# A linear-attention tail whose VK states are folded into the projection weights, with denominators of four blocks made side by side

## What was changed

The masked state is transposed (`turn`) and multiplied into the projection weights (`fold`), once per state, which gives `FOLDED[w][b]`; `project` then works on the divided q by these weights, and the numerator matmuls of `attend` are gone. The K sums become a 128x32 matrix (16 of its columns are heads). `denominators(a)` makes the denominators of the four blocks of one group w (two images, two halves) by four matmuls with 32 output rows each, side by side in one PSUM bank; Ln and Exp run once on that bank; `spread(i)` brings each 32-row quarter back to 128 rows by a matmul of 32 rows with a 0/1 matrix; VectorE multiplies q in place. The row stores of q of n = 2 (`store_q(8)` to `store_q(11)`) go between the gathers of n = 4 instead of behind them. The places in `after` and `LAST` change. The diff, cut to its core:

```diff
-        DEN = (arena[:, 18944:18944 + HALF], arena[:, 19456:19456 + HALF])
+        DEN = arena[:, 18944:18944 + HALF]
+        VKM = tuple(arena[:, 19456 + P * i:19456 + P * i + P] for i in range(2))
+        VKT = tuple(arena[:, 19712 + P * i:19712 + P * i + P] for i in range(2))
+        KSUM = view(arena, 4912, 6, 32)
...
-        VKS = [t.rearrange("p (i c) -> p i c", c=P) for t in (win_rest[:, 0:2 * P], win_rest[:, 2 * P:], DTW[:, 0:2 * P], DTW[:, 2 * P:])]
-        cst = sb("cst", [P, 4, P])
-        GRP8, ONES, IDENT, MASK = (cst[:, i, :] for i in range(4))
+        FOLDED = ((win_rest[:, 0:C], win_rest[:, C:]), (view(mid, 0, 4, C)[:, 0], view(mid, 0, 4, C)[:, 1]),
+                  (DTW[:, 0:C], DTW[:, C:]), (view(mid, 0, 4, C)[:, 2], view(mid, 0, 4, C)[:, 3]))
+        cst = sb("cst", [P, 5, P])
+        GRP8, ONES, IDENT, MASK, SPREAD = (cst[:, i, :] for i in range(5))
...
-        def attend_pair(u):
-
-            return (3, 0)[u % 2] if u < 8 else 3 if u == 8 else (1, 2, 3)[(u - 9) % 3]
-
-        def attended(u):
-            p, k, b, c = u // 8, u // 4 % 2, u // 2 % 2, u % 2
-            return b, p + 2 * k, c
+        def group_of(s):
+
+            return s % 2, s // 4 + s // 2 % 2 * 2
 
         def projected(v):
             return v // 8, v // 4 % 2, v // 2 % 2, v % 2
 
+        def project_bank(v):
+
+            return bank(0, v % 2) if v < 8 else bank(1 + v // 2 % 2, v % 2)
+
+        def spread_bank(a, b, c):
+
+            return bank(3, c) if a == 3 and b == 0 else bank(0, c)
+
         def after(n, j):
 
-            steps = {(0, 0): [("raw", 6)], (0, 1): [("qkv", 7)], (0, 2): [("raw", 7)], (0, 3): [("qkv", 8)],
+            steps = {(0, 0): [("fold", 1), ("raw", 6)], (0, 1): [("qkv", 7)], (0, 2): [("raw", 7)], (0, 3): [("qkv", 8)],
                      (1, 0): [("raw", 8)], (1, 1): [("qkv", 9)], (1, 2): [("raw", 9)], (1, 3): [("qkv", 10)],
-                     (2, 1): [("states", 2), ("qkv", 11)], (2, 2): [("states", 3)],
-                     (4, 0): [("attend", 0), ("attend", 1)], (4, 1): [("attend", 2), ("attend", 3)],
-                     (4, 2): [("attend", 4), ("attend", 5)], (4, 3): [("attend", 6), ("attend", 7), ("states", 4)],
-                     (5, 0): [("project", 0), ("project", 1), ("states", 5)], (5, 1): [("states", 6), ("attend", 8)],
-                     (5, 2): [("project", 2), ("project", 3), ("states", 7)], (5, 3): [("project", 4), ("project", 5)]}
+                     (2, 1): [("states", 2), ("qkv", 11)], (2, 2): [("states", 3), ("turn", 2)], (2, 3): [("fold", 2), ("turn", 3), ("den", 0)],
+                     (3, 0): [("fold", 3), ("states", 4), ("spread", 0)], (3, 1): [("states", 5), ("turn", 4), ("spread", 1)],
+                     (3, 2): [("fold", 4), ("turn", 5), ("den", 1)], (3, 3): [("fold", 5), ("spread", 2)],
+                     (4, 0): [("spread", 3)], (4, 1): [("den", 2)], (4, 2): [("spread", 4)], (4, 3): [("spread", 5)],
+                     (5, 0): [("project", 0), ("project", 1)], (5, 1): [("states", 6), ("project", 2)],
+                     (5, 2): [("states", 7), ("turn", 6), ("project", 3)], (5, 3): [("fold", 6), ("turn", 7), ("project", 4)]}
             return steps.get((n, j), [])
 
-        LAST = [("attend", 9), ("attend", 10), ("project", 6), ("project", 7), ("attend", 11), ("attend", 12), ("attend", 13),
-                ("project", 8), ("project", 9), ("attend", 14), ("project", 10), ("project", 11), ("attend", 15)] + [("project", v) for v in range(12, 16)]
+        LAST = [("fold", 7), ("project", 5), ("project", 6), ("project", 7), ("den", 3), ("begin", 8), ("begin", 9), ("begin", 10), ("begin", 11),
+                ("spread", 6), ("spread", 7)] + [("end", v) for v in range(8, 12)] + [("project", v) for v in range(12, 16)]
...
             for n in range(2, QT):
                 one, two = MADE.index((n, 0)), MADE.index((n, 1))
+                if n == 4:
+                    store_q(2 * CHUNKS)
                 take_patches(one, 0)
                 take_patches(two, 0)
+                if n == 4:
+                    store_q(2 * CHUNKS + 1)
                 load_taps(n)
                 if n < 5:
                     store_patches(n * 2 + 3)
+                if n == 4:
+                    store_q(2 * CHUNKS + 2)
                 take_patches(one, 1)
                 take_patches(two, 1)
                 if n < 4:
                     store_patches(n * 2 + 4)
                 if n == 4:
-                    for j in range(CHUNKS):
-                        store_q(2 * CHUNKS + j)
+                    store_q(2 * CHUNKS + 3)
...
-            def reciprocal(u):
-
-                act.wait_ge(S["nd_ps"], 2 * u + 2)
-                if u >= 2:
-                    act.wait_ge(S["o_rd"], u - 1)
-                act.activation(DEN[u % 2], bank(attend_pair(u), 1), ACT.Ln, bias=EPSA[:, :]).then_inc(S["den_ln"], 1)
-                act.wait_ge(S["den_ln"], u + 1)
-                act.activation(DEN[u % 2], DEN[u % 2], ACT.Exp, scale=-1.0).then_inc(S["den_rd"], 1)
+            def turned(s):
+
+                act.wait_ge(S["vt_ps"], s + 1)
+                if s >= 2:
+                    act.wait_ge(S["gw_ps"], s - 1)
+                act.activation(VKT[s % 2], bank(3, s % 2)[:, C:C + P], ACT.Copy).then_inc(S["vt_rd"], 1)
+
+            def folded(s):
+
+                b, w = group_of(s)
+                act.wait_ge(S["gw_ps"], s + 1)
+                if w % 2:
+                    act.wait_ge(S["qkv_ps"], B * QT)
+                act.activation(FOLDED[w][b], bank(3, s % 2)[:, 0:C], ACT.Copy).then_inc(S["gw_rd"], 1)
+
+            def reciprocal(a):
+
+                act.wait_ge(S["den_ps"], a + 1)
+                if a:
+                    act.wait_ge(S["bc_ps"], 2 * a)
+                act.activation(DEN, bank(0, 0), ACT.Ln, bias=EPSA[:, :]).then_inc(S["den_ln"], 1)
+                act.wait_ge(S["den_ln"], a + 1)
+                act.activation(DEN, DEN, ACT.Exp, scale=-1.0).then_inc(S["den_rd"], 1)
...
-                elif s == 4 or s == 5:
-                    pe.wait_ge(S["o_rd"], 7)
-                elif s == 7:
-                    pe.wait_ge(S["o_rd"], 9)
                 if s >= 2:
-                    pe.wait_ge(S["vks_rd"], 2 * (s - 1))
-                    pe.wait_ge(S["ks_rd"], s - 1)
+                    pe.wait_ge(S["gw_rd"], s - 1)
                 for j in range(BLK):
                     mm = pe.matmul(bank(3, s % 2)[:, 0:P + 1], KT[:, b, k, j, :], VT[:, b, k, j, :], start=(j == 0), stop=(j == BLK - 1))
                 mm.then_inc(S["vk_ps"], 1)
 
-            def attend(u):
-
-                b, w, c = attended(u)
-                pe.wait_ge(S["vks_rd"], 2 * (u // 2) + 2)
-                if u == 8:
-                    pe.wait_ge(S["vks_rd"], 14)
-                    pe.wait_ge(S["ks_rd"], 7)
-                elif u == 0:
-                    pe.wait_ge(S["vks_rd"], 8)
-                    pe.wait_ge(S["ks_rd"], 4)
-                elif u == 9:
-                    pe.wait_ge(S["cv_rd"], CHUNKS * QT)
-                elif u == 10:
-                    pe.wait_ge(S["kv_rd"], len(PIXEL_USES))
-                elif u == 11:
-                    pe.wait_ge(S["vks_rd"], 16)
-                    pe.wait_ge(S["ks_rd"], 8)
-                elif 2 <= u < 8:
-                    pe.wait_ge(S["o_rd"], u - 1)
-                elif u >= 12:
-                    pe.wait_ge(S["o_rd"], u - 2)
-                if u == 1:
+            def turn(s):
+
+                pe.wait_ge(S["vkm_rd"], s + 1)
+                pe.transpose(bank(3, s % 2)[:, C:C + P], VKM[s % 2], IDENT).then_inc(S["vt_ps"], 1)
+
+            def fold(s):
+
+                b, w = group_of(s)
+                pe.wait_ge(S["vt_rd"], s + 1)
+                pe.wait_ge(S["ks_rd"], s + 1)
+                pe.wait_ge(S["wpr_rd"], 1)
+                pe.matmul(bank(3, s % 2)[:, 0:C], VKT[s % 2], WPR[:, w, :], start=True, stop=True).then_inc(S["gw_ps"], 1)
+
+            def denominators(a):
+
+                w = a // 2 + a % 2 * 2
+                pe.wait_ge(S["ksum_rd"], 2 * a + 2)
+                if a == 0:
                     pe.wait_ge(S["pad_rd"], 4 * B * QT)
+                else:
+                    pe.wait_ge(S["o_rd"], 4 * a)
+                if a == 3:
+                    pe.wait_ge(S["pr_rd"], 8)
                 if w < 2:
-                    pe.wait_ge(S["q_rd"], 8 * w + 4 * b + 4)
+                    pe.wait_ge(S["q_rd"], 8 * w + 8)
                 else:
                     for slot in range(3):
                         pe.wait_ge(ld_q[slot], stored(slot, CHUNKS * (3 * (w - 2) + 3)))
-                for k in range(2):
-                    mm = pe.matmul(bank(attend_pair(u), k), VKS[u // 2 % 4][:, k, :], QR[b][:, w, c * HALF:(c + 1) * HALF], start=True, stop=True)
-                    mm.then_inc(S["nd_ps"], 1)
-
-            def project(v):
+                for b in range(B):
+                    for c in range(2):
```

(107 more changed lines are left out.)

## The computation

```python
qkv = einsum('bchw,oc->bohw', x, qkv_w)                # 768 channels
agg = grouped_1x1(depthwise_5x5(qkv, dw_w), pw_w)      # 768 channels
t = concatenate([qkv, agg], axis=1).reshape(B, -1, 3 * 8, N)   # N = 1024 pixels
q, k, v = relu(t[:, :, :8]), relu(t[:, :, 8:16]), t[:, :, 16:]
v = concatenate([v, ones], axis=2)
vk = einsum('bhdn,bhen->bhde', v, k)
out = einsum('bhde,bhen->bhdn', vk, q)
out = out[:, :, :-1] / (out[:, :, -1:] + 1e-15)
out = einsum('bchw,oc->bohw', out, proj_w)             # 512 -> 256 channels
x = x + out * inv + (bn_beta - bn_mean * inv)          # inv = bn_gamma / sqrt(bn_var + eps)
```

## Baseline

| | us |
|---|---|
| median of 3 runs | 752.98 (748.43 to 754.15) |
| time of the profiled execution | 746.26 |
| span of the profiled execution | 744.5 |
| TensorE matmuls busy | 665.7 (89%) |
| VectorE busy | 484.9 (65%) |
| ScalarE busy | 411.2 (55%) |
| GpSimd busy | 376.7 (51%) |
| granted clock of TensorE, mean | 0.982 of full speed |

### Profiler output for the unedited kernel

One profiled execution on the slowest core, in us unless ns is written; L12 is line 12 of the kernel. 1 busy time (PEld: TensorE's weight loads), 2 busy tenths in 40 slices (PEclk: granted clock), 3 DMA queues, 4 the chain that ended last, 5 costly groups with the idle time before them and its releaser, 6 DMA issues.

```text
span 744.5 us, 25491 instructions
## 1 busy us (share of the span) xinstructions
PE 665.7 (89%) x11540; PEld 458.5 (62%) x11540; DVE 484.9 (65%) x400; ACT 411.2 (55%) x790; POOL 376.7 (51%) x143
## 2 busy tenths in 40 slices
PE   1799986989989998999999999896899997799997
PEld 1334333779877997788987898342455554446543
DVE  5598858689989997998999899336711111123344
ACT  1435789897766776687787664021655341153031
POOL 1000248699988997898999898330001322221000
PEclk9999999999999999999999999999999999799999
DMA  7950262500262204313401000420689999850102
GB/s 201 89 50 4 79 175 88 144 14 19 68 156 60 61 18 116 89 46 105 114 18 47 18 19 4 157 47 2 146 195 226 234 224 191 140 87 15 29 15 113
DMA packets 81236, 67.44 MB, mean 91 GB/s; under 512 B 36232, under 2 KB 65928, under 8 KB 81128
## 3 DMA queue, kind: packets, MB, share of 16 engines
q1 hardware_dynamic: 80168, 65.46, 39.8%
q10 hardware_dynamic: 960, 0.35, 0.2%
HBM read 47.15 MB, written 16.57 MB: 86 GB/s over the span
## 4 chain that ended last, share of the span: by engine, by line
PE 66%; POOL 10%; ACT 8%; DVE 8%; issue 4%; DMA 3%; SPq 1%; POOLq 0%; DVEq 0%; ACTq 0%
PE PS L1112 22%; PE PS L1226 8%; PE PS L1134 5%; POOL X L550 5%; PE PS L996 5%; PE PS L1307 4%; PE PS L1294 4%; PE PS L1281 3%; PE PS L1161 3%; POOL arena L550 2%; POOL WIN L550 2%; PE PS L968 2%; PE PS L1131 2%; PE PS L1249 2%; PE PS L976 1%
## 5 line engine op out<-in xcount | busy, mean ns | idle before, releaser
L550 POOL TENSOR_TENSOR X<-X,spare 128x2048 f32<-128x2048 f32 x32 | 146.6, 4584 | 20.9 <-DVE X L1537 10.9
L1112 PE MATMUL PS<-mid,arena 128*32 128x128 f32 x4096 | 137.2, 273 | 7.5 <-issue 5.8
L1112 PEld LDWEIGHTS PS<-mid,arena 128*32 128x32 f32 x4096 | 121.3, 110 | 19.8 <-issue 12.8
L1112 PE MATMUL PS<-WPR,arena 128*32 128x128 f32 x2048 | 129.1, 273 | 4.8 <-issue 2.5
L1112 PE MATMUL PS<-APROD,arena 128*32 128x128 f32 x2048 | 128.6, 273 | 2.5 <-issue 2.5
L1112 PEld LDWEIGHTS PS<-WPR,arena 128*32 128x32 f32 x2048 | 112.3, 110 | 15.8 <-issue 8.5
L1112 PEld LDWEIGHTS PS<-APROD,arena 128*32 128x32 f32 x2048 | 110.9, 110 | 2.5 <-issue 2.0
L798 ACT ACTIVATE arena<-arena,small 128x512 f32<-128x512 f32 (+1 forms) x150 | 99.5, 712 | 19.5 <-DVE X L1537 10.9
L575 POOL TENSOR_TENSOR arena<-arena,PWR 128x512 f32<-128x512 f32 x36 | 37.4, 1068 | 94.4 <-PE PS L1226 94.3
L1226 PE MATMUL PS<-arena 128*64 128x256 f32 x576 | 69.3, 390 | 9.7 <-DVE arena L1629 9.7
L550 POOL TENSOR_TENSOR WIN<-WIN,spare 128x2048 f32<-128x2048 f32 x16 | 73.3, 4582 | 8.8 <-DVE WIN L1537 6.8
(11 more groups left out here) (180 smaller groups left out, 1143.4 us busy)
## 6 DMA issues: line engine op xcount, KB each, us to landing
arena<-patch_rows SPq DMA_DIRECT2D x48, 324.0 KB, 6.7
arena<-dt_rows SPq DMA_DIRECT2D x56, 256.0 KB, 4.0
patch_rows<-arena SPq DMA_DIRECT2D x12, 648.0 KB, 8.0
X<-in_x SPq DMA_DIRECT2D x4, 1024.0 KB, 7.4
dt_rows<-arena SPq DMA_DIRECT2D x8, 512.0 KB, 2.6
spare<-c_rows SPq DMA_DIRECT2D x64, 64.0 KB, 2.2
tap_rows<-WPR SPq DMA_DIRECT2D x24, 88.0 KB, 7.4
small<-tap_rows SPq DMA_DIRECT2D x12, 176.0 KB, 8.8
```

The source lines that it names most:

```text
L550: pool.tensor_tensor(HB[s % 4], HB[s % 4], CROW[:, k % 2:k % 2 + 1, :].broadcast_to([P, QN, HALF]), ALU.mult).then_inc(S["g_rd"], 1)
L1112: mm = pe.matmul(PS[32 * n:32 * n + 32, 4 + i, j * P:(j + 1) * P], DXT[:, DT_ * b + g, 4 * h + j, 32 * i:32 * i + 32], DIAGB[k % 2][n][:, ...
```

## On the chip

New time over old: 0.9709, so faster.

The changed kernel took 730.52 us (median of 4 runs, 727.32 to 731.63) against 752.39 us before (four runs, 748.43 to 754.15): ratio 0.9709, 95% interval 0.966 to 0.9759, so 21.9 us less. The forecast was 738, range 729 to 748.

The account below looks back on a forecast made before the run. TensorE was taken to bound the kernel from the first convolution on. 11.8 us for the hole plus 8 for matmuls, less 5 for added waits, made about 15 us off: 738 us, range 729 to 748.

Parts of the forecast that it names:

- a hole in TensorE's work: Chunk 8's row store, behind gathers, makes TensorE wait 9.7 us and slows the next chunk; moving it gives back 11.8 us.
- fewer matmuls: TensorE's 32 attend matmuls, 27.5 us, give way to 16 to 23 us: a gain of 5 to 11, taken as 8.
- added waits: New TensorE waits in the tail and at the early turns, taken as 5 us lost.
- its way to a slower kernel: Stores delay patches, the hole moves, new steps stall TensorE: 12 us not won, some 15 added, 760; over 1% slower 0.04.
- The open term: Sixteen spreads on TensorE: 13.8 us one after the other, or 6.9 if pairs overlap.
- 3 us for the tail: Waits around the last denominators, with four projections (6.9 us) to cover them: 3 us lost.
- 2 for the early turns: Waits at the early transposes of the masked state: 2 us lost.
- two things that the last denominators need: In the tail: chunk 23's rows, some 10 us after its convolution, and all first-half additions, 1.07 us each.
- Ln, Exp and the last divisions: Ln and Exp hide behind begun projections; VectorE's last four divisions and eight additions, 11.4 us, just fit under TensorE.

## Afterwards

### Why the prediction was right, and where steps of it were not

The prediction added up 11.8 us for a hole in TensorE's work and 8 us for fewer matmuls, and took off 5 us for added waits: 15 off, 738 us. Measured were 730.5 us, 21.9 less by the medians. By the traces 23.5 us are gone from the first convolution to the end; a turn and a fold ahead of it cost 0.5. The forecast was 7.5 us too cautious. A chunk, in what follows, is one of the 24 quarters of the convolution, numbered from 0, 12 matmuls each.

**The main cause.** TensorE bounds the kernel from the first convolution on, and the change takes two things from it: a wait of 9.7 us with a slow chunk behind it (4.84 instead of 2.74 us), together 11.8, and matmuls of 11.0 us. That its time reaches the end was shown from both sides: issuing the denominator and spread matmuls twice made the changed kernel 9.4 us longer, just what they took; leaving 13.8 us of numerator matmuls out of the kernel before made it 11.2 us shorter, with as many Ln, Exp and divisions as ever. That ScalarE does 8 Ln and Exp instead of 32 is not where the time comes from: in the kernel before, from the first convolution on, TensorE waited 0.5 us for a division (and with it for the Ln and Exp ahead), and at most 0.6 us more, ahead of a state, where the profile names no releaser and the program asks for a division.

**The hole: right in size, wrong in its cause.** The step said that the place of the row stores behind the gathers makes the hole and that moving them gives back 11.8 us. Moved alone, in the kernel before, they gave 6.8 us. The next wait, 3.5 us with a slow chunk of 4.43 us, came where the copy of chunk 14 needs the buffer that the row store of chunk 11 frees. The prediction had a moved hole only as its way to a slower kernel. The other part came from work: the change puts folds, denominators, two states and spreads between chunks 11 and 15, and TensorE had something to do while the rows landed. With the stores put back behind the gathers the changed kernel's hole was 3.8 us, not 9.7, and it lost 6.2 us; with its stores moved, but this work placed from chunk 16 on and most projections behind the last chunk, it lost 7.6, of which 5.7 were a wait of 4.0 us for the copy of chunk 14 and the slow chunk behind it. The step followed the one buffer that waited and did not ask which store came next once that one was early. The change does both things, and so this term held for a reason that the prediction did not have: that was luck.

**The matmuls: mis-sized by 3 us.** The 32 matmuls of attend were 27.5 us. In their place stand, on TensorE's chain (times in us):

| | predicted | measured |
|---|---|---|
| four sets of denominators | 3.6 | 1.00 + 0.99 + 1.00 + 1.07 = 4.1 |
| eight folds | 3.4 | 4 x 0.63 + 4 x 0.43 = 4.2 |
| eight turns (transposes) | 2 | 7 x 0.11 = 0.8, one stands in a wait |
| sixteen spreads | 6.9 to 13.8 | 6 x 1.06 + 1.08 = 7.4 |

That is 16.5, a gain of 11.0, where 8 was taken from a range of 5 to 11 (its own terms add up to 15.9 at the least, a gain of 11.6). The open term was whether two matmuls of 32 input rows overlap when they lie in different rows of the array: they do, and four as well (1.06 us for two, 1.08 for four).

The Trainium skill, "TensorE: Matmul & The Clock Gate", section "Measured speedup vs the span model", has 3.07 times for four matmuls of 32 input rows and 512 columns side by side. The trace agrees: four spreads in 1.08 us, against 4 x 0.86 = 3.44 for one after the other, is 3.2 times.

**The waits: 5 us taken, 0.5 measured.** The step took 3 us for the tail and 2 for the early turns. In the tail the last denominators waited 1.3 us and the end of the begun projections 1.0 us for a division. The prediction named two things that the last denominators need: the rows of chunk 23, some 10 us after its convolution by a store of 6.75 us, and the additions of all first-half projections. The trace has that convolution end at 697.1 and the rows landed by 703, as the last store was issued from 699.76 to 700.35 and none took over 2.5 us from there. The denominators started at 706.41, right behind the last of the additions:

```profile
...
705.20 1.01 DVE L1688 TENSOR_TENSOR X<-PS,X 128x512 f32<-128x512 f32 x1 [0.65 <-PE PS L1346]
...
```

The profile names no releaser for this wait; the program asks for this addition there, and the wait is 1.26 us in each of the four profiles of the changed kernel and its variants. The early turns and the early fold made no wait, only their own matmuls (0.43 + 0.11), counted above. Against that, three waits of the kernel before are gone:

```profile
...
PE PS L1281 <- DVE DTW L1604: 0.7, 1, 0.7
PE PS L1249 <- issue: 0.6, 1, 0.6
PE PS L1294 <- DVE mid L1610: 0.5, 1, 0.5
```

Ln, Exp and the last divisions were covered by the begun projections nearly as forecast (VectorE's last four divisions and eight additions are 4 x 0.692 + 8 x 1.07 = 11.3 us, for which the prediction has 11.4).

Put right, the sum is 11.8 + 11.0 - 1.3 - 1.0 + 1.8 = 22.3 us, against 21.9 by the medians and 23.0 by the traces. The 7.5 us by which the sum was short are thus 3 us of matmuls and 4.5 us of waits that were taken too large.

### What to carry to other kernels

When a transfer frees a buffer late, list the transfers behind it too and ask where the hole goes once the first one is early; then look for work of the bounding engine that depends on none of them and place it there. Weights that can absorb a small per-head matrix once per state take a full-width matmul per block off TensorE, and the narrow ones left over are cheap if they lie side by side in the array: here four took 1.00 to 1.08 us, against 0.86 for one of full width, while two alone took 1.06. Judge a change of 1% by the stage that it touches, not by two spans: in three kernels that are the same up to the first convolution (the one before, the same without numerators, the same with its stores moved) it started at 560.1, 562.5 and 563.8 us.

### What was not expected of the hardware

The slow chunk behind a wait does not shrink with the wait. In the kernel before, the chunk behind 9.7 us of waiting took 4.84 us in place of 2.74, and without the numerators 5.39 behind 9.5 us. With the stores moved alone it took 4.43 us behind 3.5 us, with the attention work placed late the same behind 4.0, and with the stores of the changed kernel put back 5.17 behind 3.8. The rows of the slow chunk before and of what follows it, with the granted clock ahead of the DMA share:

```profile
...
637.75:642.50 4.75, 4.75 (x24) 2.56 (x24) 0.69 (x1) 0.00 (x0) 0.00 (x0) 0.56 0.47 83
642.50:744.50 102.00, 95.70 (x466) 50.45 (x464) 37.78 (x55) 29.68 (x40) 13.10 (x14) 1.00 0.27 61
...
```

A mean of 0.56 is the lower of the two levels, 1.2 GHz, for most of the chunk, and then full speed to the end. Where the chunk took 5.17 us the mean was 0.53. Behind the wait of 1.3 us in the tail after, the granted clock stayed at 1.00 (706.4 to 711.1 us).

Going over to narrow matmuls and back costs something. A pair of spreads takes 1.06 us and its repetition 0.85, a set of denominators 1.00 and 0.85, and a fold 0.63 us right behind a convolution but 0.43 behind a transpose or a projection. Eight instructions of projections take 3.63 us right behind denominators or a convolution, and 3.44 behind transposes. The Trainium skill, "TensorEngine Tiling (Array Packing)", section "Key Properties", says that changing the tiling mode drains TensorE; the 0.15 to 0.2 us more on each entry agree with it, though no run here took a drain apart from other causes.
